# Moving a branch of the mixing into the balancing, and three of its products to VectorE

## The chip, the cores and the metric

One core of a Trainium2 chip (trn2). The time is the device time of one execution in microseconds (us). The program is written engine by engine: each engine (PE is TensorE, DVE is VectorE, ACT is ScalarE, POOL is GpSimd, SP issues DMAs) has its own instruction stream, and waits on semaphores order them.

## The reference

Four updates of x (2048 rows of 512) follow one another: cross attention, a mixing of four streams, a second attention, a mixture of experts. The change is in the second. Of its function only this matters (x is the layer-normalised x; n = 4 streams of C = 128 columns each):

```python
x_norm = x * rsqrt(mean(x * x) + RMS_EPS)
H_res = sinkhorn_log((x_norm @ W_res.T).reshape(B, T, n, n) + H_res_base)   # 50 iterations
H_pre = softmax(x_norm @ W_pre.T + H_pre_base)
H_post = softmax(x_norm @ W_post.T + H_post_base)
g = sigmoid(gate)[0]
H_res = (1.0 - g) * I + g * H_res
x_pre = einsum('btnc,btn->btc', x_streams, H_pre)
y = x_pre @ W_branch
x_mixed = einsum('btij,btjc->btic', H_res, x_streams)
y_distributed = einsum('btc,btn->btnc', y, H_post)
return x_mixed + y_distributed      # times tanh(g_ffn[0]), added to x
```

`sinkhorn_log` normalises each row's 4x4 matrix alternately by rows and by columns.

## The kernel before, in words

The 2048 rows are T = 16 tiles of 128 rows; row r of a tile lies on partition r, so `x_all` is [128, 16, 512] and stays in SBUF. The program is a sequence of blocks with a barrier of all engines between them. Three of them make up the second update:

- **Logits** (lines 929 to 988). VectorE normalises tile k into one of two buffers `y2` (`norm`, line 940), TensorE turns it (`turn`, 962) and multiplies it with the 24 weight columns (`logits`, 970), ScalarE copies both results. Pool splits the last expert weights meanwhile.
- **Balancing** (lines 992 to 1191). `zz` holds the 16 logits of H_res for each row, for all tiles at once: [128, 16 x 16]. In three blocks of 16 rounds VectorE multiplies `kern` by a factor a row (`scale_rows`, 1127), sums columns (1129), multiplies `kern` by a factor a column (`scale_columns`, 1135), sums rows (1122). The factor is the reciprocal of the sum, which ScalarE makes as exp(-ln(sum)) (`invert`, 1053 and 1055). The tiles are handled as two halves in turn (products and sums of 128x128 elements), so that ScalarE inverts for one half while VectorE works on the other. At the end VectorE makes the softmax of the 8 weights H_pre and H_post in `pp` (1177 to 1182, one question to ScalarE), the gate, and `zz`, the final 16 weights. Pool only clears `zeros`, which SP spreads over two DRAM buffers.
- **Mixing** (lines 1195 to 1303). A weighted sum of streams over a tile is a matrix product with a diagonal matrix: weight times identity. For each tile Pool makes four diagonals `pre` of H_pre and eight of the 16 diagonals `mixer` of `zz` (`diagonals`, 1234), ScalarE the other eight (1260). TensorE sums the streams with `pre` (1214; the result comes out turned), does the 16 products with `mixer` (1222), and multiplies the copy `xpT` (ScalarE, 1264) with W_branch (1226). VectorE normalises the tile again (`norm`, 1273), adds the mixed tile to `x_all` (1278), adds the branch to each of the four streams with its post weight (1282), and takes mean and variance for the next layer norm (`row_stats`, 758 to 761). Two buffers of each kind alternate; `own.link` makes VectorE wait for its own last instruction.

What sets the order around the change is written out by hand: each engine's stream, with `at_least(engine, semaphore, value)` as its waits.

Of the kernel before, what the change touches and what calls it, by code (L numbers as in the profile page):

```python
# [16 lines left out]
class Count:  # L17
# [26 lines left out]
    def link(self, instruction):  # L44
        self.mark(instruction)
        self.wait()


def flamingo_program(nc, x, ctx_kv, wq, wk, wv, wo, bo, rms_gain, gates, w24, base24, sig_gate, w_branch,
# [4 lines left out]
    ROWS, N = x.shape  # L54
    P = 128
# [23 lines left out]
    with ctx:  # L79
# [101 lines left out]
        def at_least(engine, semaphore, value):  # L181

            if not isinstance(value, int) or value > 0:
                engine.wait_ge(semaphore, value)
# [733 lines left out]
        pp = H.enter_context(nc.sbuf_tensor("pp", [P, T, 2, S], f32))  # L918


        with ExitStack() as R:
            y2 = R.enter_context(nc.sbuf_tensor("y2a", [P, 2, N], f32))
# [4 lines left out]
            with nc.Block() as block:  # L927
# [29 lines left out]
                def _(pe):  # L957
                    def turn(k, place):
                        at_least(pe, y_ready, k + 1)
                        at_least(pe, yT_ready, k - 1)  # L960
                        for c in range(NC):
                            last = nc.tensor.transpose(psum[place][:, c * P:(c + 1) * P],
                                                       y2[:, place, c * P:(c + 1) * P], ident)
# [10 lines left out]
                    staged(nc.tensor, ((turn, 0), (logits, 1)), 1)  # L974
# [17 lines left out]
        with ExitStack() as R:  # L992
# [6 lines left out]
            zeros = rb("zeros", [P, N])  # L999
            to_act, from_act, summed, logged, inverted = (  # L1000
# [26 lines left out]
            with nc.Block() as block:  # L1027
                @block.gpsimd
                def _(pool):
                    nc.gpsimd.memset(zeros[:, :], 0.0).then_inc(zero_ready, 1)  # L1030
# [10 lines left out]
                def _(act):  # L1041
# [15 lines left out]
                    def invert_block(before):  # L1057
# [9 lines left out]
                    nc.scalar.preload_act_table_set("natural_log_exp_and_others")  # L1067
                    answer(flat(work), flat(work), ACT.Exp)
# [4 lines left out]
                    with nc.scalar.Fori(0, REFRESHES) as k:  # L1073
                        invert_block(TURNS * k)
# [4 lines left out]
                    invert_block(TURNS * REFRESHES)  # L1079
                    answer(pp[:, :, :, :].rearrange("p t a k -> p (t a k)"),  # L1080
                           pp[:, :, :, :].rearrange("p t a k -> p (t a k)"), ACT.Exp)
# [3 lines left out]
                def _(dve):  # L1085
# [10 lines left out]

                    own.link(V.tensor_scalar(zz[:, :, :], lg[:, :, 0:S * S], 1.0 / TAU, None, ALU.mult))
# [78 lines left out]
                    pm_ = mxs[:, 0:2 * T]  # L1176
                    own.link(V.tensor_copy(pf, lg[:, :, S * S:24].rearrange("p t (a k) -> p t a k", k=S)))
# [1080 lines left out]
```

## Time and profile before

| | |
|---|---|
| median of 3 runs | 1553.97 us (1549.82 to 1556.13) |
| the profiled execution's own time | 1553.49 us |
| its span in the trace | 1551.7 us |
| busy: TensorE, VectorE, ScalarE, Pool | 78%, 66%, 49%, 50% |
| balancing | 654.2 to 793.0 us |
| mixing | 793.0 to 877.9 us |

The span starts with the first instruction and ends with the last; 1.8 us of the execution's time lie outside it. Busy shares are averages over stages that have different limits, so what the change does is to be read from the two stages that it touches. A matrix product of fp32 appears as two instructions of TensorE. PEclk is the share of TensorE's clock that was granted. In a timeline a row is one instruction or several of a kind that follow each other, with the start, the time and, in brackets, how long the engine had been idle and what ended that.

### The profile page before, as it was taken

The page shows a single profiled execution, that of the slowest core. Times are in us where ns is not written, and L with a number is a line of the kernel's source. Part 1 is how long each engine was busy: PE and PEld are TensorE (multiplying, and loading weights), DVE is VectorE, ACT ScalarE, POOL GpSimd, SP SyncE. Part 2 cuts the span into 40 slices and gives each one's busy share as a digit, 9 for nine tenths or more (in the row PEclk, how much of TensorE's full clock was granted, in tenths as well). Part 3 has the DMA queues.
Part 4 walks back from the last instruction along what each step waited for, and adds up shares of the span by engine and source line. Part 5 has one row for each costly group of instructions (what it writes and reads, how often), then busy time and mean ns, then how long its engine had stood idle before and what let it go on. Part 6 is the DMA issues. An engine that isn't in the chain of part 4 may idle for free. (4 is left out here: it accounts for less than half of the span.)

```text
span 1551.7 us, 30254 instructions
## 1 busy us (share of the span) xinstructions
PE 1213.8 (78%) x8231; PEld 946.6 (61%) x8231; DVE 1018.9 (66%) x2627; ACT 757.1 (49%) x1817; POOL 776.7 (50%) x831
## 2 busy tenths in 40 slices
PE   5789999999899966800059766676999999998997
PEld 3566666666666655800059633445788878776885
DVE  7987788877778748398977798776333333332338
ACT  4677787777777721376745222210333333333331
POOL 4788888888888834400036232001354544554540
PEclk9999999999999975555579775658999999999999
DMA  7343344433444334550000001304569788999977
GB/s 244 106 141 111 119 138 131 148 114 108 139 137 135 105 116 170 200 192 0 0 1 0 0 0 68 121 5 191 159 112 265 150 230 251 262 257 285 272 169 271
DMA packets 92025, 218.05 MB, mean 141 GB/s; under 512 B 15200, under 2 KB 15456, under 8 KB 87328
## 3 DMA queue, kind: packets, MB, share of 16 engines
q1 hardware_dynamic: 73440, 172.17, 32.3%
q0 software_dynamic: 18496, 44.78, 14.6%
q8 instruction: 45, 0.74, 0.2%
q14 instruction: 44, 0.36, 0.1%
HBM read 125.29 MB, written 91.62 MB: 140 GB/s over the span
## 5 line engine op out<-in xcount | busy, mean ns | idle before, releaser
L1657 POOL DMA_INDIRECT xg<-normed,token_of x79 | 77.6, 983 | 240.8 <-DVEq L2083 115.0
L2101 DVE TENSOR_TENSOR xt_lo<-bank,xt_hi 128x512 fp32r<-128x512 f32 x89 | 61.5, 691 | 176.5 <-ACT xt_hi L1908 176.5
L1664 POOL DMA_INDIRECT routed<-out_sb,comb x79 | 125.4, 1588 | 77.5 <-DMA routed<-out_sb,comb 55.7
L1774 PE MATMUL bank<-ring_hi,xt_hi 128*128 (+1 forms) x356 | 150.1, 421 | 13.9 <-SPq L1594 11.6
L1774 PE MATMUL bank<-ring_hi,xt_lo 128*128 (+1 forms) x356 | 142.1, 399 | 0.0
L1774 PE MATMUL bank<-ring_lo,xt_hi 128*128 (+1 forms) x356 | 141.4, 397 | 0.0
L684 DVE TENSOR_REDUCE nmax<-bank 128x1 f32<-128x512 f32 x128 | 88.0, 687 | 74.6 <-PE bank L425 73.9
L588 POOL TENSOR_TENSOR halves<-eq 128x256 f32<-128x256 f32 x128 | 105.9, 827 | 58.8 <-ACT eq L547 58.7
L1890 ACT ACTIVATE silu<-bank 128x256 f32<-128x256 f32 x95 | 36.5, 384 | 201.6 <-PE bank L1774 201.4
L598 POOL TENSOR_TENSOR pq_sb<-eq,rq 128x512 f32<-128x512 f32 x128 | 133.5, 1043 | 0.0
L1214 PE MATMUL bank<-pre,y 128*128 128x128 f32 x128 | 17.9, 286 | 142.2 <-DVE y L1273 142.2
L536 ACT ACTIVATE ek<-bank,nmax 128x512 f32<-128x512 f32 x128 | 88.0, 687 | 66.0 <-DVE nmax L684 65.6
L2089 DVE TENSOR_TENSOR zs<-silu,bank 128x256 f32<-128x256 f32 x95 | 39.9, 420 | 112.1 <-ACT silu L1890 111.7
L1903 ACT ACTIVATE out_sb<-bank,slot_weight 128x512 f32<-128x512 f32 x79 | 54.3, 688 | 116.4 <-DMA routed<-out_sb,comb 62.8
L613 POOL TENSOR_TENSOR piece_lo<-piece,piece_hi 128x512 fp32r<-128x512 f32 x80 | 104.2, 1303 | 6.4
L437 PE MATMUL bank<-cst,pq_sb 128*128 128x128 f32 x512 | 82.6, 284 | 26.7 <-issue 25.9
L1214 PEld LDWEIGHTS bank<-pre,y 128*128 128x128 f32 x128 | 16.4, 201 | 142.3 <-DVE y L1273 142.3
L1234 POOL TENSOR_TENSOR pre<-cst,pp 128x512 f32<-128x512 f32 x16 | 16.8, 1050 | 164.1 <-SPq L1204 138.4
L529 ACT ACTIVATE ekT<-bank 128x512 f32<-128x512 f32 x128 | 75.9, 593 | 40.8 <-PE bank L416 39.6
L695 DVE TENSOR_TENSOR qs<-bank,mx 128x512 f32<-128x512 f32 x128 | 88.5, 692 | 5.5
L547 ACT ACTIVATE eq<-qs 128x512 f32<-128x512 f32 x128 | 80.8, 631 | 23.2 <-DVE qs L695 18.9
L691 DVE TENSOR_REDUCE mx<-bank 128x8 f32<-128x512 f32 x128 | 87.1, 680 | 0.0
(346 smaller groups left out, 3597.8 us busy)
## 6 DMA issues: line engine op xcount, KB each, us to landing
ring_hi<-w_hi SPq DMA_DIRECT2D x18, 1536.0 KB, 8.1
ring_lo<-w_lo SPq DMA_DIRECT2D x18, 1536.0 KB, 12.9
w_hi<-piece_hi SPq DMA_DIRECT2D x80, 256.0 KB, 2.1
w_lo<-piece_lo SPq DMA_DIRECT2D x80, 256.0 KB, 2.4
piece<-in_wgu SPq DMA_DIRECT2D x64, 256.0 KB, 3.6
routed<-zeros SPq DMA_DIRECT2D x34, 256.0 KB, 3.0
comb<-routed SPq DMA_DIRECT2D x32, 256.0 KB, 4.6
ct<-in_ctx_kv SPq DMA_DIRECT2D x16, 256.0 KB, 3.6
```

The costliest lines, as they stand in the source:

```text
L437: last = nc.tensor.transpose(tr[:, h * P:(h + 1) * P], pq_sb[:, (s - 3) % 4, h * P:(h + 1) * P], ident)
L536: nc.scalar.activation(ek[:, s % 2, :], pk[:, :], ACT.Exp, bias=nmax[:, s:s + 1], accum_out=sk[:, parity, s:s + 1]).then_inc(ek_ready, 1)
L547: nc.scalar.activation(eq[:, s % 4, :], qs[:, s % 2, :], ACT.Exp).then_inc(eq_ready, 1)
L588: nc.gpsimd.tensor_tensor(halves[:, :, :], e[:, :, 0:D // 2], e[:, :, D // 2:D], ALU.add).then_inc(half_summed, 1)
L598: nc.gpsimd.tensor_tensor(pq_sb[:, k, :].rearrange("p (h d) -> p h d", d=D), eq[:, k, :].rearrange("p (h d) -> p h d", d=D), rq[:, k, :].u ...
L613: nc.gpsimd.tensor_tensor(piece_lo[:, place, :], piece[:, place, :], piece_hi[:, place, :].bitcast(f32), ALU.subtract).then_inc(piece_spli ...
L684: nc.vector.tensor_reduce(nmax[:, s:s + 1], pk[:, :], AX, ALU.max, negate=True).then_inc(kmax_ready, 1)
L691: maxima = own.mark(nc.vector.tensor_reduce(mx[:, s % 2, :], logits, AX, ALU.max))
L695: nc.vector.tensor_tensor(qs[:, s % 2, :].rearrange("p (h d) -> p h d", d=D), logits, mx[:, s % 2, :].unsqueeze(2).broadcast_to([P, HEADS, ...
L1657: G.indirect_dma_start(xg[:, j % 4, :], None, normed, bass.IndirectOffsetOnAxis(index, 0)).then_inc(xg_loaded[j % 4], 16)
L1664: G.indirect_dma_start(routed[a % 2], bass.IndirectOffsetOnAxis(row_to[:, a:a + 1], 0), out_sb[:, a % 3, :], None, compute_op=ALU.add).the ...
L1774: last = nc.tensor.matmul(gu_bank[n % 2][:, :].rearrange("p (r m i) -> p r m i", r=1, m=2), v[:, c, :], w[:, :, :, c, :], start=(c == 0 an ...
```

## The change

The branch (the weighted sum with `pre`, its copy, the product with W_branch, and the addition to `x_all` with the post weights) moves from the mixing into the balancing. For that the normalised tiles stay in SBUF (`y_all`, 32 KB a partition), the softmax of the weights comes ahead of the balancing, Pool adds the branch (two instructions a tile), and ScalarE copies the branch from PSUM, its two copies a tile placed between inversions. In the mixing TensorE does 13 of the 16 products; the last three terms of the fourth stream are added by VectorE from `y_all`. ScalarE makes 7 diagonals a tile and Pool 6.

```diff
         pp = H.enter_context(nc.sbuf_tensor("pp", [P, T, 2, S], f32))
+        y_all = H.enter_context(nc.sbuf_tensor("y_all", [P, T, N], f32))
...
                     def norm(k, place):
-                        at_least(dve, y_turned, k - 1)
-                        nc.vector.tensor_scalar(y2[:, place, :], at(x_all, k), at(mv, k, slice(0, 1)), at(rstd, k),
+                        nc.vector.sem_inc(passed)
+                        nc.vector.tensor_scalar(at(y_all, k), at(x_all, k), at(mv, k, slice(0, 1)), at(rstd, k),
                                                 ALU.subtract, ALU.mult).then_inc(y_ready, 1)
...
+            mixes_ready, added, post_ready = Again(mt_done, 1), Again(ct_copied, T), Again(ct_done, T)
+            TILES_OF_BLOCK = (T + 2) // 3
...
+                    at_least(pool, mixes_ready, 1)
+
+                    def diagonals(t):
+                        at_least(pool, xp_done, t - 1)
+                        G.tensor_tensor(pre[:, t % 2, :, :], ident.unsqueeze(1).broadcast_to([P, S, P]),
+                                        pp[:, t, 0, :].unsqueeze(2).broadcast_to([P, S, P]), ALU.mult).then_inc(pre_ready, 1)
+
+                    def add(t):
+                        pool.wait_ge(yb_copied, t + 1)
+                        at_least(pool, added, t)
+                        G.tensor_tensor(posted[:, :, :], yb[:, t % 2, :].unsqueeze(1).broadcast_to([P, S, P]),
+                                        pp[:, t, 1, :].unsqueeze(2).broadcast_to([P, S, P]), ALU.mult).then_inc(post_ready.semaphore, 1)
+                        at_least(pool, post_ready, t + 1)
+                        G.tensor_tensor(x_all[:, t, :], x_all[:, t, :], posted[:, :, :].rearrange("p k n -> p (k n)"),
+                                        ALU.add).then_inc(added.semaphore, 1)
+
+                    for t in range(T + 2):
+                        if t < T:
+                            diagonals(t)
+                        if 0 <= t - 2 < T:
+                            add(t - 2)
+
+                @block.tensor
+                def _(pe):
+                    for t in range(T + 1):
+                        if t < T:
+                            pe.wait_ge(pre_ready, t + 1)
+                            at_least(pe, xpT_ready, t - 1)
+                            for j in range(S):
+                                last = nc.tensor.matmul(psum[t % 2][:, 0:P], stream(y_all, t, j), pre[:, t % 2, j, :],
+                                                        start=(j == 0), stop=(j == S - 1))
+                            last.then_inc(xp_done, 1)
+                        if t:
+                            pe.wait_ge(xpT_ready, t)
+                            at_least(pe, yb_copied, t - 2)
+                            nc.tensor.matmul(psum[2 + (t - 1) % 2][:, 0:P], xpT[:, (t - 1) % 2, :], wb_sb[:, :],
+                                             start=True, stop=True).then_inc(yb_done, 1)
...
+                    def branch(t, step, place):
+
+                        if step == 5:
+                            act.wait_ge(xp_done, t + 1)
+                            nc.scalar.activation(xpT[:, place, :], psum[place][:, 0:P], ACT.Copy).then_inc(xpT_ready, 1)
+                        if step == 9:
+                            act.wait_ge(yb_done, t + 1)
+                            at_least(act, added, t - 1)
+                            nc.scalar.activation(yb[:, place, :], psum[2 + place][:, 0:P], ACT.Copy).then_inc(yb_copied, 1)
...
                                         invert(out_, in_, before + k, h)
+                                        if k // 10 < tiles:
+                                            branch(first + k // 10, k % 10, k // 10 % 2)
...
+            ON_PE, SHARE = S * (S - 1) + 1, 7
...
-                            for k in range(S):
-                                for j in range(S):
-                                    last = nc.tensor.matmul(psum[4 + i][:, k * P:(k + 1) * P], mixer[:, i, S * k + j, :],
-                                                            y2[:, i, j * P:(j + 1) * P], start=(j == 0), stop=(j == S - 1))
+                            for n in range(ON_PE):
+                                k, j = n // S, n % S
+                                last = nc.tensor.matmul(psum[4 + i][:, k * P:(k + 1) * P], mixer[:, i, n, :],
+                                                        stream(y_all, t, j), start=(j == 0), stop=(j == S - 1 or n == ON_PE - 1))
                             last.then_inc(mix_done, 1)
...
                         own.link(V.tensor_tensor(at(x_all, t), at(x_all, t), psum[4 + i][:, :], ALU.add))
-                        dve.wait_ge(yb_done, t + 1)
-                        for k in range(S):
-                            stream = at(x_all, t, slice(k * P, (k + 1) * P))
-                            last = V.scalar_tensor_tensor(out=stream, in0=psum[2 + i][:, 0:P],
-                                                          scalar=at(pp, t, 1, slice(k, k + 1)), in1=stream,
-                                                          op0=ALU.mult, op1=ALU.add)
...
+                        V.sem_inc(added_up)
+                        last_stream = at(x_all, t, slice((S - 1) * P, S * P))
+                        for n in range(ON_PE, S * S):
+                            own.link(V.scalar_tensor_tensor(out=last_stream, in0=at(y_all, t, slice(n % S * P, (n % S + 1) * P)),
+                                                            scalar=at(zz, t, slice(n, n + 1)), in1=last_stream,
+                                                            op0=ALU.mult, op1=ALU.add))
                         row_stats(own, t, i)
```

`Again` names a semaphore that an earlier stage used, with the count that it had reached. In the three blocks of the balancing the branch takes 6, 6 and 4 tiles.

Pool in the balancing, as the change has it, from the barrier ahead of the stage (before, the block ends for Pool behind line 1030's memset):

```order
L1054 MEMSET zeros 128x512
L1059 TENSOR_TENSOR pre<-cst,pp 128x512 [waits mt_done]
L1059 TENSOR_TENSOR pre<-cst,pp 128x512
L1059 TENSOR_TENSOR pre<-cst,pp 128x512 [waits xp_done]
L1065 TENSOR_TENSOR posted<-yb,pp 128x512 [waits yb_copied]
L1068 TENSOR_TENSOR x_all<-x_all,posted 128x512 [waits ct_done]
L1059 TENSOR_TENSOR pre<-cst,pp 128x512 [waits xp_done]
```

Pool has three instructions a tile: product, addition, and the diagonals of the tile after the next, which wait for nothing new.

ScalarE in a block of the balancing, as the change has it (`sums` and `csum` are the row and column sums, `ra` and `cb` their reciprocals):

```order
L1116 ACTIVATE ra<-logs 128x32 [waits logged]
L1121 ISA
L1122 ACTIVATE xpT<-bank 128x128 [waits xp_done]
L1113 REGISTER_ALU
L1114 ACTIVATE logs<-sums 128x32 [waits summed]
L1116 ACTIVATE ra<-logs 128x32 [waits logged]
...
L1116 ACTIVATE ra<-logs 128x32 [waits logged]
L192 REGISTER_ALU [waits yb_done]
L1126 ACTIVATE yb<-bank 128x128 [waits ct_copied]
```

A copy stands between the exponential of one half and the logarithm of the other; before, these followed each other.

VectorE's loop of the mixing, before, from its add to the next tile's:

```order
L1278 TENSOR_TENSOR x_all<-x_all,bank 128x512
L42 REGISTER_ALU
L1282 ISA [waits yb_done,dve_own]
L1282 SCALAR_TENSOR_TENSOR x_all<-bank,pp,x_all 128x128
L1282 ISA
L1282 SCALAR_TENSOR_TENSOR x_all<-bank,pp,x_all 128x128
```

And now:

```order
L1326 TENSOR_TENSOR x_all<-x_all,bank 128x512
L42 REGISTER_ALU
L1330 ISA [waits dve_own]
L1330 ISA
L1330 SCALAR_TENSOR_TENSOR x_all<-y_all,zz,x_all 128x128
L42 REGISTER_ALU
L1330 ISA [waits dve_own]
L1330 SCALAR_TENSOR_TENSOR x_all<-y_all,zz,x_all 128x128
L42 REGISTER_ALU
L1330 ISA [waits dve_own]
```

Four independent instructions with a PSUM input give way to three that wait for one another and read SBUF only; the normalisation behind the statistics is gone.

## Rows read from the trace of the kernel before

**Rows 1.** two stretches, balancing and mixing: us, busy (count) of each engine, PEclk, DMA

```profile
654.20:793.00 138.80, 0.00 (x0) 0.00 (x0) 123.94 (x423) 90.11 (x386) 0.52 (x1) 0.50 0.17 65
793.00:877.90 84.90, 77.42 (x672) 77.23 (x672) 58.92 (x156) 42.66 (x144) 46.63 (x32) 0.94 0.00 1
```

**Rows 2.** timeline of the balancing: start us, us, engine, line, operation [idle]

```profile
720.93 0.29 DVE L1127 TENSOR_TENSOR work<-kern,ra 128x128 f32<-128x128 f32 x1
...
721.26 0.38 DVE L1129 TENSOR_REDUCE csum<-work 128x32 f32<-128x128 f32 x1
...
721.55 0.29 DVE L1127 TENSOR_TENSOR work<-kern,ra 128x128 f32<-128x128 f32 x1
721.67 0.23 ACT L1053 ACTIVATE logs<-csum 128x32 f32<-128x32 f32 x1 [0.17 <-DVE csum L1129]
...
721.93 0.23 ACT L1055 ACTIVATE cb<-logs 128x32 f32<-128x32 f32 x1
722.20 0.29 DVE L1135 TENSOR_TENSOR work<-kern,cb 128x128 f32<-128x128 f32 x1
...
723.37 0.29 DVE L1127 TENSOR_TENSOR work<-kern,ra 128x128 f32<-128x128 f32 x1
```

**Rows 3.** timeline, VectorE beside Pool, both reading SBUF

```profile
564.62 1.26 POOL L839 TENSOR_TENSOR later_a<-later_a 128x512 fp32r<-128x512 f32 x1
564.72 1.31 DVE L194 SCALAR_TENSOR_TENSOR r_all<-ln_tmp,r_all 128x128 f32<-128x128 f32 x1
...
304.15 1.04 POOL L598 TENSOR_TENSOR pq_sb<-eq,rq 128x512 f32<-128x512 f32 x1
...
304.22 0.29 DVE L700 TENSOR_REDUCE sumq<-quarters 128x8 f32<-128x128 f32 x1 [0.96 <-POOL quarters L592]
...
304.78 0.96 DVE L637 TENSOR_TENSOR sy<-y,sy 64x512 fp32r<-64x512 f32 x1
```

**Rows 4.** single lines: durations ns min/median/max, first and last start us

```profile
L194 DVE SCALAR_TENSOR_TENSOR r_all<-ln_tmp,r_all x3: 291/293/1309, 562.5 to 564.7; 128x128 f32<-128x128 f32 x3
...
L839 POOL TENSOR_TENSOR later_b<-later_b x10: 1263/1272/1440, 615.3 to 643.4; 128x512 fp32r<-128x512 f32 x10
...
L1234 POOL TENSOR_TENSOR pre<-cst,pp x16: 1039/1039/1217, 793.1 to 862.6; 128x512 f32<-128x512 f32 x16
```

**Rows 5.** timeline of the mixing, one tile in steady state

```profile
824.94 0.69 DVE L1278 TENSOR_TENSOR x_all<-x_all,bank 128x512 f32 x1 [0.56 <-PE bank L1222]
...
825.74 3.74 PE L1222 MATMUL bank<-y,mixer 128*128 128x128 f32 x32
825.79 1.12 DVE L1282 SCALAR_TENSOR_TENSOR x_all<-bank,pp,x_all 128x128 f32 x4 [0.17 <-DVE x_all L1278]
825.94 0.28 ACT L1264 ACTIVATE xpT<-bank 128x128 f32<-128x128 f32 x1 [1.73 <-PE bank L1214]
826.05 1.90 POOL L1234 TENSOR_TENSOR mixer<-cst,zz 128x1024 f32<-128x1024 f32 x1
826.11 2.44 ACT L1260 ACTIVATE mixer<-cst,zz 128x128 f32<-128x128 f32 x8
827.05 0.69 DVE L758 BATCH_NORM_STATS2 stats<-x_all 128x6 f32 x1
...
828.23 0.17 DVE L761 TENSOR_SCALAR mv<-moments 128x2 f32 x1 [0.15 <-DVE moments L760]
...
829.63 0.69 DVE L1278 TENSOR_TENSOR x_all<-x_all,bank 128x512 f32 x1 [0.56 <-PE bank L1222]
```

**Rows 6.** timeline, first and last tile of the mixing

```profile
801.49 0.69 DVE L1278 TENSOR_TENSOR x_all<-x_all,bank 128x512 f32 x1 [5.03 <-PE bank L1222]
...
871.72 0.69 DVE L1278 TENSOR_TENSOR x_all<-x_all,bank 128x512 f32<-128x512 f32 x1 [1.49 <-PE bank L1222]
```

**Rows 7.** short stretches, the second in the stage after the mixing: PE first, PEclk

```profile
798.00:800.00 2.00, 2.00 (x16) 0.77 0.00 0
...
900.00:910.00 10.00, 6.79 (x21) 3.73 (x22) 9.90 (x20) 2.54 (x5) 2.86 (x4) 0.74 0.00 0
```

More of the change, by code:

```diff
@@ L183, in at_least @@
             if not isinstance(value, int) or value > 0:
-                engine.wait_ge(semaphore, value)
+                if isinstance(semaphore, Again):
+                    engine.wait_ge(semaphore.semaphore, semaphore.counted + value)
+                else:
+                    engine.wait_ge(semaphore, value)
         def rsqrt(own, v, y, a, b):
@@ L961, in turn @@
                         for c in range(NC):
-                            last = nc.tensor.transpose(psum[place][:, c * P:(c + 1) * P],
-                                                       y2[:, place, c * P:(c + 1) * P], ident)
+                            last = nc.tensor.transpose(psum[place][:, c * P:(c + 1) * P], stream(y_all, k, c), ident)
                         last.then_inc(y_turned, 1)
@@ L972, in logits @@
                         last.then_inc(lg_done, 1)
-                    staged(nc.tensor, ((turn, 0), (logits, 1)), 1)
+                    for t in range(T + 1):
+                        if t < T:
+                            turn(t, t % 2)
+                        if t:
+                            logits(t - 1, (t - 1) % 2)
                 @block.scalar
@@ L1055, in invert, with invert_block @@
                         nc.scalar.activation(out_[:, cols], logs[:, cols], ACT.Exp, scale=-1.0).then_inc(inverted, 1)
-                    def invert_block(before):
+                    def branch(t, step, place):
[6 more added lines that the diff above has]
+                            nc.scalar.activation(yb[:, place, :], psum[2 + place][:, 0:P], ACT.Copy).then_inc(yb_copied, 1)
+                    def invert_block(before, first, tiles):
                         k = 0
@@ L1232, in _ @@
                 def _(pool):
-                    def diagonals(out_, weights, count):
-                        return nc.gpsimd.tensor_tensor(
-                            out_, ident.unsqueeze(1).broadcast_to([P, count, P]),
-                            weights.unsqueeze(2).broadcast_to([P, count, P]), ALU.mult)
                     def pair(u):
@@ L1243, in pair @@
                             if isinstance(t, int):
[L1244 removed]
+                                weights = zz[:, t, SHARE:ON_PE]
                             else:
[L1246 to L1249 removed]
+                                weights = zz[:, bass.ds(t, 1), SHARE:ON_PE].rearrange("p a k -> p (a k)")
+                            nc.gpsimd.tensor_tensor(
+                                mixer[:, i, SHARE:ON_PE, :], ident.unsqueeze(1).broadcast_to([P, ON_PE - SHARE, P]),
+                                weights.unsqueeze(2).broadcast_to([P, ON_PE - SHARE, P]), ALU.mult).then_inc(mixer_pool, 1)
                     turns(nc.gpsimd, T // 2, pair)
@@ L1258, in pair @@
                             at_least(act, mix_done, t - 1)
-                            for k in range(SHARE, S * S):
+                            for k in range(SHARE):
                                 last = nc.scalar.activation(mixer[:, i, k, :], ident, ACT.Copy,
```

91 lines of the change are left out of this document (35 added, 56 removed).

## The prediction

> **What bounds the kernel in the stretches that change.** First the busy table of two stretches [rows 1]. In the balancing (138.8 us) VectorE is busy 123.9 us, ScalarE 90.1, TensorE nothing, and Pool 0.5: two engines look free. In the mixing (84.9 us) TensorE is busy 77.4 us and VectorE 58.9. So work goes from where TensorE is full to where it is empty. What the table can't show is what Pool costs VectorE once both are at work.
>
> Next the timeline of the balancing [rows 2]. Each half of the 16 tiles goes round: product on VectorE (0.29 us), sum (0.38 or 0.29), logarithm and exponential on ScalarE (0.23 each), next product. The two halves take turns, one round of all four products lasts 723.37 - 720.93 = 2.44 us, so a product starts every 0.61 us. Neither engine has room: the exponential ends at 722.16 and the product that needs it starts at 722.20. VectorE alone could do a round in 0.33 + 0.29 (a sum's start to the next product's, 721.26 to 721.55) for each half, and 0.05 less where the sum is the shorter one: some 2.38 us. A delay of either engine therefore goes nearly whole into the stage.
>
> Then the mixing, one tile in steady state [rows 5]: the adds of consecutive tiles start at 824.94 and 829.63, 4.69 us apart. TensorE issues 42 matrix instructions in that time (two for each of 21 fp32 products: 16 of the mixing, 4 of the weighted sum, 1 of the branch), 0.1117 us each, without a pause; VectorE idles 0.56 us for it in every tile. TensorE is the bound, at the full clock.
>
> Last, what VectorE and Pool do to each other [rows 3, 4]. At 564.72 a 128x128 instruction of VectorE with two SBUF inputs, 0.29 us long at its fastest, takes 1.31: a Pool instruction runs until 565.88, and VectorE's ends 0.15 later. At 304.78 a tensor_tensor with two SBUF inputs (the form of the balancing's products) begins while Pool multiplies with a broadcast operand (the form of the new diagonals) until 305.19, and takes 0.96 us. The sum between them, with one SBUF input (304.22), keeps its 0.29 beside the same Pool instruction. So the two take turns, whole instructions at a time, where VectorE reads two tensors of SBUF. VectorE's first 0.14 us pass before it needs its turn. Pool waits as well: its 1.27 us subtraction reaches 1.44, its diagonals 1.22 instead of 1.04 [rows 4]. I take the same 0.14 us for it.
>
> **The change, part by part.**
>
> *Normalised tiles kept whole (y_all).* In the logits stage the same 16 normalisations are issued, with no wait for a free buffer. TensorE sets that stage's end; I put it at 0, and at most 0.5 us either way. In the mixing the 16 normalisations go.
>
> *The softmax of the weights, moved ahead of the balancing.* The same seven instructions and one question to ScalarE, 0 in sum. The gain is that Pool may start early.
>
> *Pool in the balancing.* New are 16 diagonals of 128x512 (1.04 us), 16 products yb times post weights (same shape and broadcast form: 1.04) and 16 additions of 128x512 with two full inputs (1.27, as the subtraction of that size) [rows 4]: 3.35 us a tile. It has about 7 us for a tile (ScalarE passes one in ten inversions of 0.61), so Pool keeps up. Its cost is the products of VectorE that it holds up. From the end of ScalarE's copy of yb, time 0:
> - Pool's product starts at 0.05 (from one engine's end to another's start the trace has 0.03 to 0.1), has its turn from 0.19 to 1.09. VectorE's next product waits for an inversion that starts now (0.03 + 0.23 + 0.03 + 0.23 + 0.03), starts at 0.55 and needs its turn at 0.69: held 0.40. It ends at 1.24.
> - Pool's addition follows at 1.14 and has the turn from 1.28 to 2.41. VectorE's next product starts at 1.24 + 0.04 + 0.29 = 1.57, needs it at 1.71: held 0.70, ends at 2.56.
> - The next tile's diagonals, ready to go, get it until 3.50; the product that needs it at 2.56 + 0.04 + 0.29 + 0.14 = 3.03 is held 0.47.
>
> Together 1.57 us a tile, 25.1 us for 16. Bounds: 0, if such short products slip in; 3.35 x 16 = 53.6, if each Pool instruction holds up VectorE for its full length. The sum stands nearest to the row at 564.72, whose size is exactly that of the balancing's operands.
>
> *ScalarE in the balancing.* Two copies of a 128x128 bank a tile, 0.28 us each as xpT took [rows 5], 32 in all. Between an exponential and the next logarithm ScalarE has 0.61 - 0.49 = 0.12 us. A copy with its start takes 0.31 + 0.03: 0.22 us too long, 32 times: 7.0 us. Behind it in the queue stands the other half's inversion, and VectorE waits for that. Bounds 0 (all of them hidden where Pool holds up VectorE anyway) and 32 x 0.31 = 9.9. Against both delays VectorE can win back 2.44 - 2.38 = 0.06 us in each of some 48 rounds where it was ScalarE's chain that paced it: -2.5. What the copies wait for is ready: TensorE's 8 and 2 instructions a tile fit into 2 us of the 2.4 between the two copies even at 0.22 each. **Balancing: 25.1 + 7.0 - 2.5 = +29.6 us.**
>
> *The mixing.* TensorE keeps 13 products, 26 instructions: 26 x 0.1117 = 2.90 us. VectorE loses four instructions (825.79 to 827.05: 1.26 us) and the normalisation (0.67, from 828.40 to 829.07, where the idle 0.56 begins), and keeps 0.85 up to the end of its add's gap and 1.35 for the statistics [rows 5]. It gains three chained instructions of 128x128, two SBUF inputs: 0.29 each, as line 194's [rows 4], with the 0.15 that a wait in this loop costs (828.23's idle): 1.34 with rounding. With 0.07 for a further register instruction and 0.12 for the loop's, a tile is 0.85 + 0.07 + 1.34 + 1.35 + 0.12 = 3.73 us: VectorE is now the bound. For the same three instructions the Trainium skill has another rule (Vector Engine (DVE) Microarchitecture Reference, Points that are easy to get wrong): a scalar_tensor_tensor with two SBUF sources that are not bf16 runs at half the rate. By it each would take 0.13 us more, and the sum 6.4; the trace's 0.29, the same as an ordinary product's, does not agree, and I go by the trace.
>
> Pool's diagonals for six products, between 1.04 (four) and 1.90 (eight), are 1.47 us, and start 0.1 after TensorE has finished a tile. With TensorE starting 0.2 after VectorE's add, its 2.90 and Pool's 0.1 + 1.47 end 4.67 after that add. VectorE's first chained instruction of the next tile needs its turn at P + 0.37, P being the time a tile takes: held 4.30 - P, and P = 3.73 + (4.30 - P), so **P = 4.02 us**. Bounds: 3.73 (not held) and 3.73 + 1.47 = 5.20.
>
> The first add: ScalarE's seven diagonals (eight took 2.44 us, [rows 5]) let TensorE start at 793.0 + 2.14 + 0.1 = 795.2. It is slow (0.22 us an instruction) until about 799.5: the share 0.77 of [rows 7] puts the rise near 799 before, and it now starts later. That makes 19 instructions, and the other 7 end it at 800.6, where the add was at 801.49 [rows 6]. The last add: 800.6 + 15 x 4.02 = 860.9. Behind it lay 877.90 - 871.72 = 6.18 us [rows 1, 6]; now 0.27 more for the longer chain. The end is 867.35 instead of 877.90. **Mixing: -10.5 us.**
>
> Sum: +29.6 - 10.5 = +19.1 us. On the profiled execution's 1553.5 us that is 1572.6; its time lies 0.5 us under the median of the runs shown, so I predict **1573 us**, slower by 1.2%. Nothing behind the mixing changes its work, so the shift stays to the end.
>
> **The rivals.**
>
> *Faster: Pool does not hold up the balancing.* The place is the balancing's products, the price 25.1 us, and with it the 0.29 of each of the mixing's 15 tiles. The sum becomes 7.0 - 2.5 = +4.5 and -10.5 - 4.4 = -14.9: -10.4, 1543. The point where the sign turns is a loss to Pool of (10.5 - 4.5) / 16 = 0.4 us a tile where I have 1.57. For it: the products are a quarter of the size of the one at 304.78, and most of a round is sums. Against it: 564.72 had that size. The Trainium skill (GPSIMD Engine Reference, Key points) says that Pool shares its SBUF interfaces with VectorE and contends with instructions that have two SBUF inputs; by it this case falls. Chance 0.08.
>
> *Half the loss.* Pool's instructions fall where VectorE waits for ScalarE's copies anyway: half of 25.1, so 1560. The copies and Pool's product do follow one another; but the addition and the diagonals don't fall there. Chance 0.14.
>
> *Full length.* Every Pool instruction costs its 1.04 or 1.27: 53.6 + 4.5 - 10.5 = +47.6, 1601. VectorE would have to stand from Pool's first moment. Against it: it has sums to do meanwhile. Chance 0.06.
>
> *The clock.* TensorE now pauses 1.1 us in each 4.02. In the stage behind, where it has pauses too, 0.74 of the clock was granted [rows 7], both levels mixed, 1.2 and 2.4 GHz. At 0.74 a tile's 2.90 us become 3.9, still under 4.02: free. At the lower level throughout they are 5.8, 1.8 over: 15 x 1.8 = 27 more, 1600. But then it would have no pause, and without one the clock rose at 799 [rows 7]. The Trainium skill (TensorE: Matmul & The Clock Gate, HAM oscillation) describes such a fall in kernels whose matmuls come in bursts; by it this case gains weight. Chance 0.06.
>
> **Chances and range.** My case has 0.66 (1565 to 1585, from 1.1 to 2.2 us lost to Pool a tile). Some 0.5%, 8 us, is what a measurement of this kernel can tell from no change. Half the loss lies just under that edge: its 0.14 counts as slower and same in equal parts. Faster 0.08, same 0.07, slower 0.85. The range takes in the half case and most of the way to the two dear ones: 1556 to 1596.
>
> **What would show it.** In the changed profile: the balancing's products (mean 0.29) rise towards 0.65, with single ones at 1.0, while its sums stay; the stage lasts near 168 us instead of 138.8; ScalarE's logarithm behind a copy starts late. The mixing lasts near 74 us, TensorE idle a quarter of it behind VectorE's add, a first chained instruction of about 0.6, the others 0.29. I am wrong if the products keep 0.29 beside Pool, if the mixing's clock is 0.5, or if the logits stage moves by over 1 us.

## The result, and the profile after

| | before | after |
|---|---|---|
| median (lowest to highest), us | 1554.06 (1549.82 to 1556.13), 4 runs | 1575.52 (1572.27 to 1582.56), 4 runs |
| profiled execution, its span | 1553.49, 1551.7 | 1572.27, 1570.2 |
| balancing | 138.8 | 165.2 |
| mixing | 85.0 | 82.0 |
| from one add to the next in it (mean of 15) | 4.68 | 4.453 |

The stages run from Pool's clearing of `zeros` to ScalarE's first diagonal of the mixing, and from there to the first normalisation of the next update. After over before is 1.0162, 95% interval [1.0135, 1.0189]: slower by 1.6% (the two medians alone give 1.4%). The balancing costs 26.4 us and the mixing gives back 3.0 of the 10.5 expected. The stage sum, +23.4, stands near the medians' difference of 21.5. Behind the mixing, where nothing changed, the profiled execution after was some 5 us shorter (665.5 against 670.5 to the same last add); that stretch lay between 665.5 and 675.7 in all the kernels below, whatever they changed, so I don't read the change in it.

The table of windows of the changed kernel, columns as in [rows 1], the balancing and the mixing but for its last 1.2 us:

```profile
654.20:819.20 165.00, 40.42 (x160) 35.42 (x160) 148.92 (x423) 94.84 (x418) 54.12 (x49) 0.51 0.15 54
819.20:900.30 81.10, 52.15 (x416) 49.76 (x416) 51.02 (x123) 34.36 (x112) 23.50 (x16) 0.92 0.00 0
```

VectorE has the same 423 instructions in the balancing and is busy 148.9 us with them instead of 123.9 [rows 1]: 25 of the 26.4 us are inside its instructions, not between them. ScalarE's 32 more instructions add 4.7 us of busy time. The granted clock of the mixing is 0.92, slow start included, and 1.00 from 827 to 894 us, although TensorE pauses in every tile there.

The costliest groups of VectorE in the changed kernel's balancing (busy us, mean ns of one | idle before):

```profile
L1209 DVE TENSOR_TENSOR work<-kern,ra 128x128 f32<-128x128 f32 x98 | 40.6, 415 | 1.7 <-ACT ra L1116 1.1
L1217 DVE TENSOR_TENSOR work<-kern,cb 128x128 f32<-128x128 f32 x92 | 39.7, 431 | 0.9
L1211 DVE TENSOR_REDUCE csum<-work 128x32 f32<-128x128 f32 x98 | 36.9, 376 | 3.4
L1204 DVE TENSOR_REDUCE sums<-work 128x32 f32<-128x128 f32 x92 | 26.3, 286 | 3.2
```

Of these only the products grew: before they took 28.4 and 26.9 us (290 and 292 ns each), so 25.0 more together. The sums, with one input from SBUF, are at 376 and 286 ns as before. One tile's work of Pool in the changed kernel's timeline shows where:

```profile
722.43 0.23 ACT L1116 ACTIVATE ra<-logs 128x32 f32<-128x32 f32 x1
...
722.57 0.26 ACT L1126 ACTIVATE yb<-bank 128x128 f32<-128x128 f32 x1
722.69 0.29 DVE L1209 TENSOR_TENSOR work<-kern,ra 128x128 f32<-128x128 f32 x1
722.78 0.23 ACT L1114 ACTIVATE logs<-sums 128x32 f32<-128x32 f32 x1
722.90 1.04 POOL L1065 TENSOR_TENSOR posted<-yb,pp 128x512 f32<-128x512 f32 x1 [9.00 <-ACT yb L1126]
723.02 0.38 DVE L1211 TENSOR_REDUCE csum<-work 128x32 f32<-128x128 f32 x1
...
723.32 0.77 DVE L1209 TENSOR_TENSOR work<-kern,ra 128x128 f32<-128x128 f32 x1
...
724.02 1.26 POOL L1068 TENSOR_TENSOR x_all<-x_all,posted 128x512 f32<-128x512 f32 x1
724.12 0.38 DVE L1211 TENSOR_REDUCE csum<-work 128x32 f32<-128x128 f32 x1
724.42 1.01 DVE L1217 TENSOR_TENSOR work<-kern,cb 128x128 f32<-128x128 f32 x1
...
725.24 1.09 POOL L1059 TENSOR_TENSOR pre<-cst,pp 128x512 f32<-128x512 f32 x1
725.46 0.28 DVE L1204 TENSOR_REDUCE sums<-work 128x32 f32<-128x128 f32 x1
725.66 0.81 DVE L1217 TENSOR_TENSOR work<-kern,cb 128x128 f32<-128x128 f32 x1
```

Each product meets one Pool instruction and ends about 0.15 us after it: 723.94 and 724.09, 725.28 and 725.43, 726.33 and 726.47. They are held 0.48, 0.72 and 0.52 us over their 0.29, where 0.40, 0.70 and 0.47 were expected. In all, 45 of the 190 products take over 0.35 us. Pool has 48 such instructions in the stage, and its first three ran ahead of the rounds, so that one product was held for each of the others.

The mixing of the changed kernel, two tiles of its timeline:

```profile
846.12 1.47 POOL L1302 TENSOR_TENSOR mixer<-cst,zz 128x768 f32<-128x768 f32 x1 [2.67 <-PE bank L1285]
846.48 0.69 DVE L1326 TENSOR_TENSOR x_all<-x_all,bank 128x512 f32 x1 [0.34 <-issue]
...
847.37 3.16 PE L1285 MATMUL bank<-y_all,mixer 128*128 x26 [1.52 <-DVEq L1327]
847.57 0.35 DVE L1330 SCALAR_TENSOR_TENSOR x_all<-y_all,zz,x_all  x1 [0.40 <-DVE x_all L1326]
848.11 0.35 DVE L1330 SCALAR_TENSOR_TENSOR x_all<-y_all,zz,x_all  x1 [0.19 <-DVE x_all L1330]
848.61 0.35 DVE L1330 SCALAR_TENSOR_TENSOR x_all<-y_all,zz,x_all  x1 [0.16 <-DVE x_all L1330]
849.12 0.69 DVE L768 BATCH_NORM_STATS2 stats<-x_all 128x6 f32 x1 [0.15 <-DVE x_all L1330]
...
850.51 0.69 DVE L1326 TENSOR_TENSOR x_all<-x_all,bank 128x512 f32 x1
...
850.80 1.47 POOL L1302 TENSOR_TENSOR mixer<-cst,zz 128x768 f32<-128x768 f32 x1 [3.21 <-PE bank L1285]
...
851.51 3.16 PE L1285 MATMUL bank<-y_all,mixer 128*128 x26 [0.98 <-DVEq L1327]
851.60 0.82 DVE L1330 SCALAR_TENSOR_TENSOR x_all<-y_all,zz,x_all  x1 [0.40 <-DVE x_all L1326]
...
855.30 0.69 DVE L1326 TENSOR_TENSOR x_all<-x_all,bank 128x512 f32 x1 [0.34 <-issue]
```

TensorE idles 1.52 and 0.98 us until VectorE's add: VectorE is the bound, as predicted. But its undisturbed tile takes 850.51 - 846.48 = 4.03 us, not 3.73. In the other, Pool ends at 852.27 and the first chained instruction at 852.42: 0.47 held. In front of every second add stand 0.34 us of "issue", the turn of VectorE's loop over pairs of tiles. So the steady tiles take 4.04 and 4.79 us in turn: Pool holds up every second one.

### The profile page after: what moved, and what is told of

It is laid out like the page before. It is cut to its first block and busy times, and to the rows that moved or that the text cites. A ratio compares the mean times of both kernels' runs of the same rounds, so it can differ in the third digit from the quotient of the medians.

```text
span 1570.2 us, 30152 instructions
## 1 busy us (share of the span) xinstructions
PE 1226.5 (78%) x8135; PEld 954.9 (61%) x8135; DVE 1037.3 (66%) x2595; ACT 753.5 (48%) x1817; POOL 806.9 (51%) x863
## 5 line engine op out<-in xcount | busy, mean ns | idle before, releaser
L447 PE MATMUL bank<-cst,pq_sb 128*128 128x128 f32 x512 | 82.7, 284 | 26.6 <-issue 25.8
L1090 PE MATMUL bank<-wb_sb,xpT 128*128 128x128 f32 x32 | 12.7, 502 | 95.3 <-ACT xpT L1122 95.3
L1285 PE MATMUL bank<-y_all,mixer 128*128 (+1 forms) x416 | 52.2, 286 | 43.7 <-ACT mixer L1314 27.6
L388 PE MATMUL bank<-ekT,ctxT 128*64 128x128 f32 x1024 | 84.6, 286 | 1.5 <-ACT g_sb L535 0.8
```

What stands on the lines that cost most here:

```text
L388: last = nc.tensor.matmul(pg[C * b:C * b + C, c * P:(c + 1) * P], ctxT[:, place, i, C * b:C * b + C], ekT[:, (2 * c + b) % 4, i, :], start ...
L447: last = nc.tensor.transpose(tr[:, h * P:(h + 1) * P], pq_sb[:, (s - 3) % 4, h * P:(h + 1) * P], ident)
```

## The experiments

Theory A: the loss is VectorE's products taking turns with Pool's instructions on SBUF; ScalarE's copies cost some us besides; in the mixing VectorE's chain is the bound. Theory B: the copies, or the moved work as such, cost most of it. The stages tell more than the whole time, and are steadier. The times are medians for e3 (10 runs), e5 and e6 (6 each), and single runs for the others.

| kernel | its time | before, beside it | balancing | add to add | mixing |
|---|---|---|---|---|---|
| e1_pool_alone | 1577.74 | 1551.65 | 164.6 | 4.68 | 84.8 |
| e2_copies_alone | 1553.41 | 1551.65 | 138.8 | 4.68 | 84.7 |
| e3_kern_in_psum | 1551.96 | 1551.65 | 140.9 | 4.453 | 82.4 |
| e4_all_on_pe | 1568.91 | 1551.65 | 165.2 | 3.573 | 68.1 |
| e5_psum_and_pe | 1538.46 | 1547.95 | 141.0 | 3.573 | 67.6 |
| e6_one_term_on_dve | 1539.26 | 1547.95 | 141.0 | 3.547 | 68.4 |
| e7_chain_broken | 1567.2 | 1547.95 | 165.3 | 4.173 | 77.7 |
| e8_no_pool_in_mixing | 1570.18 | 1547.95 | 165.3 | 4.173 | 79.7 |
| e9_two_pool_instructions | 1566.04 | 1552.69 | 153.8 | 4.68 | 84.4 |
| e10_pool_memsets | 1553.05 | 1552.69 | 138.9 | 4.68 | 85.1 |
| e11_before_kern_in_psum | 1554.76 | 1552.69 | 138.7 | 4.68 | 84.9 |

### The balancing: Pool or the copies

**e1_pool_alone** is the kernel before with Pool's three instructions a tile on scratch buffers, their start paced by the inversions. Nothing reads them, ScalarE has no copies.

```diff
+                    for t in range(T):
+                        block_of, i = (t // 6, t % 6)
+                        pool.wait_ge(inverted, TURNS * block_of + 10 * i + 9)
+                        for _ in range(PRODUCTS_FIRST):
+                            told(G.tensor_tensor(side[:, :, :], ident.unsqueeze(1).broadcast_to([P, S, P]),
+                                                 b24_sb[:, 0:S].unsqueeze(2).broadcast_to([P, S, P]), ALU.mult))
+                        for _ in range(ADDITIONS):
+                            told(G.tensor_tensor(other[:, :], other[:, :], side[:, :, :].rearrange("p k n -> p (k n)"), ALU.add))
...
```

> The kernel before, with Pool alone at work in its balancing: the same 48 instructions as in the change (a broadcast product, an addition with two full inputs, a broadcast product; one group a tile after the ninth inversion of each ten), on scratch tiles, with no copies on ScalarE and nothing on TensorE. Nothing of the result changes. Theory of turns (Pool and VectorE's two-SBUF-input products exclude each other): the balancing goes from 138.8 to 138.8 + 25 = 164 us, all of it in the products (mean 290 to about 420 ns), the sums keep 376 and 287 ns. Rival (ScalarE's copies cost the stage its time, Pool nothing): 139 us.

The balancing took 164.6 us, 25.8 more. VectorE's groups in this run:

```profile
L1151 DVE TENSOR_TENSOR work<-kern,ra 128x128 f32<-128x128 f32 x98 | 41.6, 424 | 1.4 <-ACT ra L1079 1.1
L1159 DVE TENSOR_TENSOR work<-kern,cb 128x128 f32<-128x128 f32 x92 | 40.3, 438 | 1.1
```

The products lost 26.6 us to work that nobody waits for; 48 of them take over 0.35 us, one for each instruction of Pool. Pool alone makes nearly the whole loss.

**e2_copies_alone** is the kernel before with ScalarE's 32 copies of PSUM at the places that the change gave them.

```diff
+                    def branch(step, place):
+
+                        if step in (5, 9):
+                            slot = 2 * (step == 9) + place
+                            nc.scalar.activation(copied[:, slot, :], psum[slot][:, 0:P], ACT.Copy)
```

> The kernel before, with ScalarE's 32 copies of a 128x128 bank alone in its balancing, at the places of the change; Pool and TensorE idle there. Nothing of the result changes. As predicted: +7.0 less what is won back, 138.8 to 143 us. As the profile of the change suggests (products +25.0, stage +26.2): about +1 us, 140. Rival (the copies are the cost, and Pool's share only looks like it): 160 us or more.

138.8 us: the copies are free. Its timeline around one:

```profile
720.82 0.23 ACT L1057 ACTIVATE ra<-logs 128x32 f32<-128x32 f32 x1
720.85 0.29 DVE L1132 TENSOR_REDUCE sums<-work 128x32 f32<-128x128 f32 x1
720.96 0.26 ACT L1063 ACTIVATE copied<-bank 128x128 f32<-128x128 f32 x1
...
721.16 0.23 ACT L1055 ACTIVATE logs<-sums 128x32 f32<-128x32 f32 x1
```

The copy starts 0.14 us after the exponential, before that has ended, and the next logarithm 0.20 after the copy. The sum that the logarithm needs ends at 721.14, so it came 0.02 after its input. From the exponential's start to that logarithm are 0.34 us; the copy fits in.

**e3_kern_in_psum** is the changed kernel with `kern` in a PSUM bank that the stage leaves free. The products then read one tensor of SBUF.

```diff
-            kern, work = rb("kern", [P, T, S * S]), rb("work", [P, T, S * S])
+            kern = psum[7][:, 0:T * S * S].rearrange("p (t k) -> p t k", k=S * S)
+            work = rb("work", [P, T, S * S])
```

> The changed kernel with one edit: kern, the tensor that every product of the balancing multiplies, lies in a PSUM bank, so that these products read one tensor of SBUF and one of PSUM. Pool's work is untouched. Theory of turns: the products no longer wait for Pool, the balancing returns from 165.0 to 138.8 + 1 to 4 = 140 to 143 us, and the time to about 1575.5 - 23 = 1552 us. Rival (Pool slows VectorE by reading SBUF at all, or by writing to it): 165 us and 1575. If a PSUM input makes a product slower by itself, all 190 products show it evenly.

The balancing fell to 140.9 us with all the moved work in it; 24.3 of 26.4 us are gone. Its products:

```profile
L1210 DVE TENSOR_TENSOR work<-bank,ra 128x128 f32<-128x128 f32 x98 | 28.1, 287 | 1.6 <-ACT ra L1117 1.1
L1218 DVE TENSOR_TENSOR work<-bank,cb 128x128 f32<-128x128 f32 x92 | 26.8, 291 | 0.4
```

Against the kernel before, the ratio is 0.9995 [0.9968, 1.0022], 10 runs. What is left of the loss, 2.1 us, lies nearly all about the rounds: the first product comes 4.1 us later in the stage than before, for the moved softmax, and the end 2.2 us sooner. The instructions on `zz` there still read SBUF alone beside Pool's first diagonals. The dearest has one SBUF tensor as its input (in the changed kernel):

```profile
657.35 2.08 POOL L1059 TENSOR_TENSOR pre<-cst,pp 128x512 f32<-128x512 f32 x2 [2.54 <-DVEq L1178]
657.37 1.17 DVE L1179 TENSOR_SCALAR zz<-lg 128x256 f32<-128x256 f32 x1 [0.16 <-DVE pp L1177]
```

The first of the two diagonals ends at about 658.39 (1.04 us), and this instruction 0.15 us later. Before, the same one took 0.63 us.

**e11_before_kern_in_psum**, the same edit on the kernel before, is the control.

> The kernel before with kern in a PSUM bank and nothing else changed: Pool rests in its balancing. Control for the run with the changed kernel: if the PSUM operand by itself costs or gives nothing, the balancing stays at 138.8 us and the products at 290 ns, and the 2.1 us that the changed kernel keeps over it with kern in PSUM lie in the instructions around the rounds, which still read two tensors of SBUF or run beside Pool's first diagonals. Rival (PSUM reads are quicker, which would hide a loss that remains): below 138 us.

138.7 us, with products of 286 and 292 ns: the place of `kern` alone gives nothing. It shields, it doesn't speed up.

**e9_two_pool_instructions** is e1 without the addition.

```diff
-            PRODUCTS_FIRST, ADDITIONS, PRODUCTS_LAST = 1, 1, 1
+            PRODUCTS_FIRST, ADDITIONS, PRODUCTS_LAST = 1, 0, 1
```

> As the run with Pool alone at work, without its 16 additions: 32 broadcast products of 1.04 us in pairs. Nothing of the result changes. Theory of turns, with the waits worked out in the prediction (0.40 for the first, 0.47 for a product that follows another Pool instruction): 16 x 0.87 = +13.9 us, the balancing 152.7 us; by the measured waits of the run with all three (0.43, 0.73, 0.59) 16 x 1.02 = +16.3, 155 us. Rival (the loss goes with Pool's busy time, 48.6 of 54 us' worth of 25.7 us): 33.6 us of 54 give +16.0, 155 us; these two come apart only in the waits of single products: by turns none longer than 0.29 + 0.6.

153.8 us, 15.0 more than before, or 0.94 a tile against e1's 1.61. The turns as worked out in the prediction had 0.87 a tile, the rival by Pool's busy time 1.0, so the stage alone doesn't tell them apart. Single products do (ns, shortest/median/longest):

```profile
L1151 DVE TENSOR_TENSOR work<-kern,ra x98: 279/291/879, 661.4 to 800.0; 128x128 f32<-128x128 f32 x98
```

None is held for longer than 0.59 us (0.6 was expected of turns), and 32 of the 190 take over 0.35 us: again one for each instruction of Pool. The stage loses 0.47 us to each, somewhat under half of its length.

**e10_pool_memsets** puts 48 memsets of 128x512 in their place, which write SBUF and read nothing.

```diff
-                        for _ in range(PRODUCTS_FIRST):
...
+                        for _ in range(3):
+                            told(G.memset(other[:, :], 0.0))
```

> The kernel before with 48 memsets of 128x512 on Pool in the balancing, in groups of three at the places of the branch: Pool writes SBUF and reads nothing. Nothing of the result changes. If any access of Pool takes the turn: each of 0.52 us holds a product up by at most 0.52 - 0.47 + 0.14 = 0.2 us, 0.1 on average, the stage +3 to +8 us. If only Pool's reading excludes VectorE's second input: 138.8 us, products at 290 ns throughout.

138.9 us: no loss. One line of Pool and the two of VectorE in it, and a piece of the timeline:

```profile
L1048 POOL MEMSET other<- x48: 525/525/527, 667.2 to 769.2; 128x512 f32 x48
```

```profile
L1145 DVE TENSOR_TENSOR work<-kern,ra 128x128 f32<-128x128 f32 x98 | 28.4, 289 | 1.4 <-ACT ra L1073 1.1
L1153 DVE TENSOR_TENSOR work<-kern,cb 128x128 f32<-128x128 f32 x92 | 26.9, 293 | 0.1
```

```profile
720.80 1.69 POOL L1048 MEMSET other<- 128x512 f32 x3 [4.35 <-ACT ra L1073]
...
721.34 0.28 DVE L1145 TENSOR_TENSOR work<-kern,ra 128x128 f32<-128x128 f32 x1
```

Of the 190 products 48 ran beside a memset, and took 291 ns on average, as the others. So it isn't Pool at work that holds these products up, nor its writes, which leaves its reads of SBUF.

### The mixing: what bounds a tile

**e8_no_pool_in_mixing** takes Pool out of the mixing; ScalarE makes all 13 diagonals.

```diff
-            ON_PE, SHARE = S * (S - 1) + 1, 7
+            ON_PE, SHARE = S * (S - 1) + 1, S * (S - 1) + 1
```

> The changed kernel with all 13 diagonals of the mixing made by ScalarE (13 x 0.305 = 3.97 us a tile) and none by Pool; VectorE's chain is as it was. Theory (0.42 us of the tile's 4.45 are waits for Pool): 4.03 to 4.1 us a tile, no instruction of the chain over 0.4 us, the mixing 77 to 78 us though its first tile is filled 1.8 us later. Rival (the chain itself varies, or TensorE is late): 4.4.

An add every 4.173 us. The chained instructions of this run, then those of the changed kernel (ns, shortest/median/longest):

```profile
L1313 DVE SCALAR_TENSOR_TENSOR x_all<-y_all,zz,x_all x48: 350/352/354, 830.0 to 893.7; - x48
```

```profile
L1330 DVE SCALAR_TENSOR_TENSOR x_all<-y_all,zz,x_all x48: 350/352/1496, 828.4 to 896.3; - x48
```

None is held here. So the unheld tile is 4.17 us, and Pool costs the changed kernel 4.453 - 4.173 = 0.28 a tile on average. That isn't even: of the 4.2 us in 15 tiles, the first two lost 1.9 (one chained instruction took 1.50 us), and after them every second tile 0.47.

**e7_chain_broken** keeps the changed kernel's 13 products and three terms, but takes the terms from three different streams, so that they needn't wait for one another.

```diff
-                        for n in range(ON_PE, S * S):
-                            own.link(V.scalar_tensor_tensor(out=last_stream, in0=at(y_all, t, slice(n % S * P, (n % S + 1) * P)),
...
+                        for k in range(1, S):
+                            n, its_stream = S * k + S - 1, at(x_all, t, slice(k * P, (k + 1) * P))
+                            own.mark(V.scalar_tensor_tensor(out=its_stream, in0=at(y_all, t, slice((S - 1) * P, S * P)),
...
+                        own.wait()
```

> The changed kernel with VectorE's three terms of the mixing taken from streams 1, 2 and 3 (the last column of each) in place of three of the last stream, so that they don't wait for one another; same count, same size, same Pool work. If the waits of the chain cost (three gaps of 0.15 to 0.19 and no overlap): a tile not held goes from 4.03 to 3.6 us, and with Pool's turn to 4.0 to 4.1 instead of 4.45. Rival (the turns with Pool alone set the tile): 4.4.

4.173 us, 0.28 less than the changed kernel; I had expected somewhat more from it. Two trios of this run:

```profile
844.96 0.88 DVE L1331 SCALAR_TENSOR_TENSOR x_all<-y_all,zz,x_all  x3 [0.40 <-DVE x_all L1327]
...
848.47 1.86 DVE L1331 SCALAR_TENSOR_TENSOR x_all<-y_all,zz,x_all  x3 [0.40 <-DVE x_all L1327]
```

An unheld trio takes 0.88 us instead of 1.39, and its tile 3.52 instead of 4.04. But after the shorter tile VectorE comes to Pool's diagonals sooner, and its next trio is held 0.98 us where the chain was held 0.47, so that the longer tiles stay at 4.79.

**e4_all_on_pe** gives TensorE all 16 products again, on the changed kernel; the branch stays moved.

```diff
-            ON_PE, SHARE = S * (S - 1) + 1, 7
+            ON_PE, SHARE = S * S, 8
...
-                        own.loop(u, 2 * (1 + 3 + 3))
+                        own.loop(u, 2 * (1 + 3))
```

> The changed kernel with all 16 products of the mixing back on TensorE (32 instructions a tile, eight diagonals each on Pool and ScalarE) and none of the three chained instructions on VectorE; the branch stays in the balancing. Theory (the chain of three, its gaps and its turns with Pool set the tile's 4.46 us): TensorE becomes the bound at 32 x 0.1117 = 3.57 us, with its turn-over at most 3.8; the mixing goes from 82.3 to about 69 to 72 us. Rival (the tile is set by the filling of the diagonals, 2.44 us on ScalarE after each finished tile, or by the clock): 4.4 us or more, 82 us.

An add every 3.573 us and a mixing of 68.1, a little under what I expected. VectorE in its timeline:

```profile
846.67 0.69 DVE L1326 TENSOR_TENSOR x_all<-x_all,bank 128x512 f32 x1 [1.31 <-PE bank L1285]
...
850.24 0.69 DVE L1326 TENSOR_TENSOR x_all<-x_all,bank 128x512 f32 x1 [1.31 <-PE bank L1285]
```

VectorE waits 1.31 us in each tile, and a tile is TensorE's 32 instructions: 32 x 0.1117 = 3.57. The three terms on VectorE are a loss of 13.9 us (82.0 against 68.1). The whole time, 1568.91, shows less of it, as the stretch behind the mixing took 675.7 us in this run, the longest of all.

### The two together

**e5_psum_and_pe** joins the edits of e3 and e4.

> The changed kernel with both edits of the first four runs: kern in a PSUM bank and all 16 products of the mixing on TensorE. Theory of turns, and the chain as what costs in the mixing: the two add up, balancing 141 us, mixing 68 us instead of 138.8 and 85.0, so 14.7 us less than the kernel before: a ratio of 0.990 to 0.992. Rival (the stage behind gives it back, because TensorE or its clock arrives there in another state): no change.

1538.46 us (6 runs, 1531.59 to 1539.78), ratio to before 0.9916 [0.9886, 0.9946]; balancing 141.0, mixing 67.6. It is faster than both kernels: moving the branch is right, with `kern` out of Pool's way and all products on TensorE.

**e6_one_term_on_dve** asks whether one term on VectorE would help it.

```diff
-            ON_PE, SHARE = S * S, 8
+            ON_PE, SHARE = S * S - 1, 10
```

> kern in a PSUM bank, 15 products on TensorE, a single term on VectorE, ten diagonals on ScalarE and five on Pool. TensorE's 30 instructions are 3.35 us, VectorE's tile 0.69 + 0.40 + 0.35 + 0.15 + 1.35 + 0.05 = 3.0, held up to 0.15 by Pool's 1.25 us: 3.35 to 3.4 us a tile instead of 3.57, the mixing 65 us, the kernel 3 us under the one with 16 products. Rival (a held first instruction sits on VectorE's path in every tile, as in the change): 3.6 us or more, and no gain.

It does not: ratio 0.992 [0.9889, 0.9951], an add every 3.547 us, which misses my number; TensorE's 30 instructions are worth 3.35. The tiles alternate between 3.35 and 3.77 us, and in the longer ones too VectorE waits for TensorE. What TensorE waits for is in its rows:

```profile
820.38 6.96 PE L1286 MATMUL bank<-y_all,mixer 128*128 x60 [0.16 <-issue]
...
824.12 3.03 ACT L1315 ACTIVATE mixer<-cst,zz 128x128 f32<-128x128 f32 x10 [0.72 <-PE bank L1286]
...
827.50 2.72 PE L1286 MATMUL bank<-y_all,mixer 128*128 x22 [0.16 <-issue]
```

TensorE is through with the first tile of this pair at about 823.99 (30 x 0.1117 and 0.26 for the last one to run out). Only then may ScalarE refill its buffer: ten diagonals, done at 827.15, and TensorE starts on them at 827.50. That is 3.61 + 0.13 + 3.03 + 0.35 = 7.12 us, the time from pair to pair. So by these rows ScalarE's share, ten diagonals instead of eight, sets the pace, and my expectation had left it out. No run gives it fewer to confirm that.

## Why the prediction was right, and where it was wrong

**Direction, size and the main mechanism** held: 1575.5 against 1573 us, in the range, slower through Pool and VectorE taking turns. The agreement is closer than the working deserves, and in part luck. It had +29.6 and -10.5; it became +26.4 and -3.0, so 4.3 us more in sum. In the profiled executions the stretch behind the mixing, which the change doesn't touch, was 5 us shorter and hid that.

**VectorE's products beside Pool** (+25.1): they lost 25.0, and e1 with e3 show it from both sides. The tile shown above lost 1.72 us where the walk through one had 1.57; over all 16 it was 1.56, as three of Pool's 48 instructions met no product. The sign by which I wanted to know it, a mean "towards 0.65", was wrong by my own sum: 25.1 us over 190 products is 0.13 each, so 0.42, and 0.415 and 0.431 it became.

The Trainium skill states the same rule (SBUF — State Buffer, SBUF: two separate sides): VectorE and GpSimd share a pair of ports, which one instruction holds for its full length, and VectorE's two-input instructions contend only with a GpSimd instruction that reads SBUF. By that rule, e3 and e10 come out as they did: 140.9 and 138.9 us. The row at 657.37 shows that an instruction of VectorE with one SBUF input can be held, too.

**ScalarE's copies** (+7.0 - 2.5) is the first step that failed. I laid copy, exponential and logarithm end to end. Instructions of ScalarE that don't need each other overlap: in e2 the copy starts 0.09 us before the exponential ends, and the logarithm 0.05 before the copy does. So a copy adds about 0.2 us, not 0.34, and from the exponential's start to the next logarithm's there is room for it. e2 measured 0. The Trainium skill has this overlap (ScalarE: Activation LUTs, What ACT_TABLE_LOAD costs): back-to-back instructions overlap by about 93 ns; in e2 the exponential ends at 721.05 and the copy starts at 720.96. What the copies came out too dear, 4.5 us, exceeds the stage's error of 3.2: the 1.4 us left come from the instructions about the rounds. I had put the moved softmax at 0 in sum; with Pool's diagonals beside it, first product 4.1 us later and end 2.3 us sooner, it cost 1.8, of which the rounds gave 0.4 back.

**The mixing** (-10.5) is the second. The bound was named rightly. VectorE's unheld tile was too cheap, 4.173 us for 3.73. By the rows shown: add to first chained instruction 1.09 for 0.92, the chain 847.57 to 849.12 1.55 for 1.34, from the statistics to the next add 1.39 for 1.47, and the loop's turn in every second tile 0.29 more (4.32 and 4.03 in e8), 0.14 a tile. That makes 0.17 + 0.21 - 0.08 + 0.14 = 0.44. In the chain, 0.06 of each instruction comes from taking line 194's 291 ns [rows 4] for one in a loop, where this form needs 352. With it the add-to-add time was 0.43 over mine, 15 x 0.43 = 6.5 of the 7.5 us missed; the first add came 0.3 late and the way out of the stage was 0.7 longer.

**Pool's share of the mixing** came out at 0.28 us a tile for 0.29, by luck. I had every tile held by 4.30 less its own time; with the unheld 4.17 that leaves 0.07. But Pool's diagonals end 5.10 us after VectorE's add (847.17 to 852.27), not 4.67: TensorE's 26 instructions last 3.16 us to the end of the last one, where I had 2.90, and Pool starts 0.27 behind them, where I had 0.1. So the held tile loses 0.47, the one after it nothing, and the first two added their 1.9 us.

**The halving rule** that I set aside (the Trainium skill, Vector Engine (DVE) Microarchitecture Reference, Points that are easy to get wrong) has a scalar_tensor_tensor with two such SBUF sources at half the rate. By that rule it would be 0.29 + 0.13 = 0.42 us; the trace has 0.352 with two SBUF inputs, so it isn't borne out.

**The rivals.** "Pool does not hold up" fell with e1; "half the loss" and "full length" with the products' 25.0 us. The clock rival fell with the 1.00 above: pauses of 1 to 1.5 us a tile didn't lower it. The logits stage didn't move.

## What to carry to other kernels

An idle Pool is not free: before moving elementwise work to it, count the two-input SBUF instructions that VectorE runs meanwhile. Here, where one came every 0.61 us, each Pool instruction cost about half of its length. Look at one-input copies and scalings as well, and see whether one operand can lie in PSUM. An idle slot of another engine may be: ask from start to start, not end to start. When VectorE takes over products from TensorE in chained steps, price every wait and the loop's turn; here three terms (1.55 us) cost more than the six TensorE instructions (0.67) they saved.

## What the runs showed of the hardware that I had not expected

- 48 memsets of Pool, 0.525 us each, cost VectorE's two-input products nothing (289 and 293 ns), where instructions of Pool that read SBUF raised them to 424 and 438. Whether one that reads a single tensor does, too, no run here tells. Another form of VectorE does seem to meet a memset. In the kernel before, the instruction below, with one SBUF tensor as its input, ends at 654.88, 0.15 us after Pool's memset of `zeros` (654.21 to 654.73); a scaling of that size, `zz<-kern,sgt`, takes 0.35 us with Pool at rest. One such row is a hint, not a proof.

```profile
654.25 0.63 DVE L1097 TENSOR_SCALAR zz<-lg 128x256 f32<-128x256 f32 x1 [0.51 <-PEq L927]
```

- The same 128x128 form of VectorE took 291 ns outside a loop [rows 4] and 352 in one (347 unchained, in e7). That addresses from registers cost it is my guess; no run tries it.
- Three links on VectorE cost 0.40, 0.19 and 0.16 us of idle, not one price each.
